# TensorE's dense stretches moved behind key halves and sort keys, and five VectorE blocks rewritten

### Which function is being tuned?

```python
# x: 64 x 256 ids.  Two reversible layers (the first attends over zeros), D=128, 8 heads of 16, 4 hashes:
def lsh_attention(x, Wqk, Wv, Wo, rots):              # qk, v: heads of x @ Wqk, x @ Wv
    rot = jnp.einsum('bhsd,hrdk->bhrsk', qk, rots)    # 4 hashes x 32 rotations
    buckets = jnp.argmax(jnp.concatenate([rot, -rot], -1), -1)
    order = jnp.argsort(buckets, axis=-1)             # chunks of 64 in sorted order
    ...                                               # softmax over own and previous chunk
    return out.mean(over the 4 hashes) @ Wo
y1 = x1 + lsh_attention(layer_norm(x2), ...); y2 = x2 + ffn(layer_norm(y1), ...)
h = (x1 + x2) / 2
h = h + linear_attention(_layernorm(h))               # ReLU q, k, v, no softmax
# product-key experts, on queries q_tok = layernorm(h):
sub_scores = jnp.einsum('nhcf,hcef->nhce', qh, keys)  # 8 heads x 2 halves x 128 keys
s, idx = jax.lax.top_k(sub_scores, 8)
all_scores = s[:, :, 0, :, None] + s[:, :, 1, None, :]; all_idx = idx0 * 128 + idx1
best_s, best_pos = jax.lax.top_k(all_scores, 8)
indices = take_along_axis(all_idx, best_pos)          # 64 experts a token, of 16384
x = gelu(einsum('nd,nhkd->nhk', q_tok, w_down_embed[indices]))
out = einsum('nhk,nhkd->nd', x * softmax(best_s), w_up_embed[indices])
return h + out
```

### Which lines change?

- TensorE: `dense_up` runs whole at the end of `head`, behind the key halves (it was cut in two, the second half behind `token_mix`). The sort keys are turned before the first four pieces of `dense_down`, not behind them. The last four pieces of `dense_down` are spread over `head`, two of them behind `chunks`. `scores` is cut in two around `mixed(10)`; ScalarE's `dense_acts` is cut accordingly.
- `hot`: the one-hots are laid out with the eight picks of a batch innermost, so that the operand that was repeated along the innermost dimension is repeated along the middle one; `spread` reads them with a stride of eight elements.
- `thresholds`: six bits instead of fourteen; `places` finds the last eight in one pass with a running sum (scan).
- `pick` and `attention_mean`: sums over hashes and chunks as additions of halves, not reductions; one product for both tiles.
- `mark`: both tiles at once in `head`, sums as additions of halves; the expert numbers of both tiles are handed to GpSimd at the end of `head` (the second tile's were handed over in `tail`, behind `dotted(10)`). `gate(k, p, 0)` moves behind the first two picks.

```diff
@@ TensorE
-            def dense_up(k, p, which):
+            def dense_up(k, p):
                 it = 2 * k + p
-                for n in which:
-                    if n == 0:
-                        pe.wait_ge(gated.sem, gated.at(it, BATCHES))
+                pe.wait_ge(gated.sem, gated.at(it, BATCHES))
+                for n in range(PIECES):
                     w = piece(k, p, PIECES + n)
...
@@ TensorE head
-                if dense:
-                    dense_down(k, p, range(PIECES // 2, PIECES))
                 mixed(1)
+                if dense:
+                    dense_down(k, p, range(4, 6))
                 mixed(2)
                 if tower:
                     chunks(it + 1)
                 if dense:
+                    dense_down(k, p, range(6, PIECES))
+                if tower:
+                    attend(it + 1, range(0, 2))
+                if dense:
                     dense_gates(k, p, 0)
-                if tower:
-                    attend(it + 1, range(0, 2))
...
                 if dense:
-                    dense_up(k, p, range(0, PIECES // 2))
+                    dense_up(k, p)
@@ TensorE tail
                 if tower:
                     token_mix(it + 2)
-                if dense:
-                    dense_up(k, p, range(PIECES // 2, PIECES))
...
                 mixed(9)
+                if tower:
+                    scores(it + 2, range(0, 4))
                 mixed(10)
                 if tower:
-                    scores(it + 2)
+                    scores(it + 2, range(4, HEADS))
                 mixed(11)
+                if tower:
+                    turn_sort_keys(it + 2)
                 if coming:
-                    dense_down(*after, range(0, PIECES // 2), first=first)
-                if tower:
-                    turn_sort_keys(it + 2)
+                    dense_down(*after, range(0, 4), first=first)
@@ ScalarE spread
-                    ins = act.activation(gate_second[:, b % 2, q, :], hot_second[:, q, :], ACT.Copy,
+                    ins = act.activation(gate_second[:, b % 2, q, :], hot_second[:, :, q], ACT.Copy,
@@ ScalarE head
-                    dense_acts(k, p, range(PIECES, 2 * PIECES))
+                    dense_acts(k, p, range(8, 12))
                     spread(k, p, 0)
                 scaled_rows(2)
                 bent(3)
                 if dense:
+                    dense_acts(k, p, range(12, 2 * PIECES))
                     spread(k, p, 1)
@@ VectorE thresholds, places
-                if bits[-1] == 0:
-                    dve.tensor_scalar(reached[:, :], keys, probe[:, 0:1], None, ALU.is_ge).then_inc(reached_ready.sem, 1)
+            def places(it):
+                keys = ps_tr[0:3 * ORDERS, 0:SEQ]
+                rank = cst[0:3 * ORDERS, C_RANK:C_RANK + 1]
+                dve.scalar_tensor_tensor(below[:, :], keys, 1.0 / SEQ, probe[:, 0:1].to_broadcast([3 * ORDERS, SEQ]),
+                                         ALU.mult, ALU.is_lt, accum_out=count[:, :])
+                step(dve.tensor_scalar(upper[:, :], probe[:, :], 1.0, float(SEQ), ALU.add, ALU.mult))
+                dve.tensor_tensor(lower[:, :], count[:, :], rank, ALU.subtract)
+                step(dve.scalar_tensor_tensor(inside[:, :], keys, upper[:, 0:1], below[:, :], ALU.is_lt, ALU.subtract))
+                step(dve.tensor_tensor_scan(below[:, :], inside[:, :], zero_col[:, 0:1].to_broadcast([3 * ORDERS, SEQ]), lower[:, 0:1], ALU.add, ALU.add))
+                step(dve.scalar_tensor_tensor(inside[:, :], below[:, :], 0.0, inside[:, :], ALU.is_gt, ALU.mult))
+                dve.scalar_tensor_tensor(reached[:, :], keys, upper[:, 0:1], inside[:, :], ALU.is_ge, ALU.add).then_inc(reached_ready.sem, 1)
@@ VectorE pick
-                for t in range(TILES):
-                    ins = dve.tensor_tensor(picked[:, head % 2, t, :, :], pv_bank(head, t)[:, 0:MASKED].rearrange("p (c v) -> p c v", v=VC),
...
-                step(ins.then_inc(pv_taken.sem, 1))
-                dve.tensor_reduce(hashed[:, head, :, :],
-                                  picked[:, head % 2, :, :, :].rearrange("p t (r c) v -> p (t r) v c", r=HASHES), AX_X, ALU.add)
+                now = picked[:, head % 2, :, :, :]
+                step(dve.tensor_tensor(now, ps_wide[head % 2][:, :].rearrange("p (t x) -> p t x", t=TILES)[:, :, 0:MASKED].rearrange("p t (c v) -> p t c v", v=VC),
...
+                four = now.rearrange("p t (r c) v -> p (t r) c v", r=HASHES)
+                step(dve.tensor_tensor(four[:, :, 0:2, :], four[:, :, 0:2, :], four[:, :, 2:4, :], ALU.add))
+                dve.tensor_tensor(hashed[:, head, :, :], four[:, :, 0, :], four[:, :, 1, :], ALU.add)
@@ VectorE mark
-            def mark(t):
-                n = slice(HEADS * t, HEADS * (t + 1))
...
-                step(dve.tensor_reduce(expert[:, :], choice.rearrange("p c n -> p n c"), AX_X, ALU.add))
+            def mark():
+                n = TILES * HEADS
...
+                step(dve.tensor_tensor(choice[:, 0:10, :], choice[:, 0:10, :], choice[:, 10:20, :], ALU.add))
+                step(dve.tensor_tensor(choice[:, 0:5, :], choice[:, 0:5, :], choice[:, 5:10, :], ALU.add))
+                step(dve.tensor_tensor(choice[:, 0:2, :], choice[:, 0:2, :], choice[:, 2:4, :], ALU.add))
+                step(dve.tensor_tensor(choice[:, 0, :], choice[:, 0, :], choice[:, 1, :], ALU.add))
+                step(dve.tensor_tensor(expert[:, :], choice[:, 0, :], choice[:, 4, :], ALU.add))
@@ VectorE hot
-                dve.tensor_tensor(hot_second[:, :, :], numbered[:, :].unsqueeze(1).to_broadcast([P, BATCH, P]),
-                                  pick_i[:, 1, q].unsqueeze(2).to_broadcast([P, BATCH, P]), ALU.is_equal)
...
+                dve.tensor_tensor(hot_second[:, :, :], numbered[:, :, :],
+                                  pick_i[:, 1, q].unsqueeze(1).to_broadcast([P, P, BATCH]), ALU.is_equal)
...
@@ VectorE head
-                    mark(0)
-                    sum_numbers()
+                    mark()
                     if p == 1:
+                        hand_over_numbers(1, 0)
                         hand_over_picks()
                     else:
-                        hand_over_numbers(1)
+                        hand_over_numbers(0, 1)
+                        hand_over_numbers(1, 2)
```

More of the change, by code:

```diff
@@ L45 @@
 KEY_BITS = 14
+PLACE_BITS = 8
 LN_EPS = 1e-5
@@ L126, in build @@
         bq3 = sb("bq3", [P, HEADS, 3])
-        cand = sb("cand", [P, CAND, ROWS], BF16)
+        cand = sb("cand", [P, CAND, 2 * TOPK], BF16)
         prio = sb("prio", [P, ROTS], BF16)
@@ L156, in build @@
         lower = sb("lower", [3 * ORDERS, 1])
+        upper = sb("upper", [3 * ORDERS, 1])
+        zero_col = sb("zero_col", [3 * ORDERS, 1])
         probe = sb("probe", [3 * ORDERS, 1])
@@ L159, in build @@
         seen = sb("seen", [P, TILES, ORDERS, CHUNKS])
+        inside = own[0:3 * ORDERS, :, :, :].rearrange("p t o c -> p (t o c)")
         below = seen[0:3 * ORDERS, :, :, :].rearrange("p t o c -> p (t o c)")
@@ L183, in build @@
         best_p = sb("best_p", [P, TILES * HEADS, TOPK], U32)
-        expert = sb("expert", [P, ROWS])
+        expert = sb("expert", [P, TILES * ROWS])
         best_bf = sb("best_bf", [P, TILES * ROWS], BF16)
@@ L203, in build @@
         pick_gate = sb("pick_gate", [P, P // 2])
-        numbered = sb("numbered", [P, P], BF16)
-        hot_second = sb("hot_second", [P, BATCH, P], BF16)
-        hot_first = sb("hot_first", [P, BATCH, RANGE], BF16)
+        numbered = sb("numbered", [P, P, BATCH], BF16)
+        hot_second = sb("hot_second", [P, P, BATCH], BF16)
+        hot_first = sb("hot_first", [P, RANGE, BATCH], BF16)
         gate_second = sb("gate_second", [P, 2, BATCH, P])
@@ L220, in build @@
         masked_flat = masked_v[:, :, :, :, :].rearrange("p t h c v -> p (t h c v)")
-        choice = masked_flat[:, 0:ROWS * CAND].rearrange("p (c n) -> p c n", c=CAND)
-        is_choice = masked_flat[:, ROWS * CAND:ROWS * CAND * 3 // 2].bitcast(BF16).rearrange("p (c n) -> p c n", c=CAND)
+        choice = masked_flat[:, 0:2 * ROWS * CAND].rearrange("p (c n) -> p c n", c=CAND)
+        is_choice = masked_flat[:, 2 * ROWS * CAND:ROWS * CAND * 3].bitcast(BF16).rearrange("p (c n) -> p c n", c=CAND)
         rot_abs = masked_flat[:, 0:2048].rearrange("p (t o k) -> p t o k", t=TILES, o=ORDERS)
@@ L561, in queries_keys, with scores @@
                     mm.then_inc(rot_in_psum.sem, 1)
[L563 to L566, removed]
+            def scores(it, heads):
+                if heads[0] == 0:
+                    pe.wait_ge(kT_ready.sem, kT_ready.at(it, 1))
+                    pe.wait_ge(abs_taken.sem, abs_taken.at(it, TILES))
+                for n in heads:
                     if n >= 4:
@@ L743, in dense_up @@
                     mm.then_inc(stream_free.sem, 1)
-                if which[-1] == PIECES - 1:
-                    pe.wait_ge(stream_free.sem, stream_free.at(it, 2 * PIECES) + STREAM)
```

(60 more changed lines are left out.)

14 lines of the change are left out of this document (5 added, 9 removed).

### What does the profiler show before the change?

One profiled execution on the slowest core, in us unless ns is written; L12 is line 12 of the kernel. 1 busy time (PEld: TensorE's weight loads), 2 busy tenths in 40 slices (PEclk: granted clock), 3 DMA queues, 4 the chain that ended last, 5 costly groups with the idle time before them and its releaser, 6 DMA issues.

```text
span 12445.5 us, 207619 instructions
## 1 busy us (share of the span) xinstructions
PE 9240.3 (74%) x61134; PEld 7768.1 (62%) x61134; DVE 9345.0 (75%) x39494; ACT 5338.6 (43%) x14826; POOL 6372.1 (51%) x6281
## 2 busy tenths in 40 slices
PE   5777777777777777777777777777777777777776
PEld 3666666666666666666666666666666666666666
DVE  6777777777777778777777787777777777777775
ACT  2444444444444443444434444444444444443444
POOL 1555455554554554545545555455455554554556
PEclk7888888888888888888888888888888888888887
DMA  1334334333343343333433434334334343343334
GB/s 46 108 111 123 102 115 120 103 118 108 107 123 103 114 121 101 116 106 112 123 102 113 118 100 122 104 113 121 103 115 117 106 118 102 115 121 103 114 113 124
DMA packets 469470, 1377.66 MB, mean 111 GB/s; under 512 B 119793, under 2 KB 137970, under 8 KB 468210
## 3 DMA queue, kind: packets, MB, share of 16 engines
q0 software_dynamic: 299584, 816.19, 23.8%
q1 hardware_dynamic: 168626, 546.49, 13.4%
HBM read 1353.82 MB, written 8.39 MB: 109 GB/s over the span
## 4 chain that ended last, share of the span: by engine, by line
PE 42%; DVE 27%; issue 10%; ACT 9%; DVEq 5%; POOL 3%; DMA 3%; SPq 0%; ACTq 0%; POOLq 0%
PE ps_mix L680 9%; PE ps_dense L713 6%; ACT ring L953 5%; PE ps_dense L729 5%; PE ps_dense L741 4%; DVE half_i L1335 4%; DVEq L1097 3%; POOL ring L463 3%; PE ps_wide L525 3%; DVE half_s L1330 2%; PE ps_wide L602 2%; DVE ring L1463 2%; ACT gate_second L973 2%; PE ps_wide L532 2%; DMA ring<-table,x_index 1%
## 5 line engine op out<-in xcount | busy, mean ns | idle before, releaser
L463 POOL DMA_INDIRECT ring<-table,x_index x6144 | 6246.8, 1017 | 5916.5 <-PE ps_mix L680 4093.6
L680 PE MATMUL ps_mix<-ring,cst 128*128 128x128 f32 x12288 | 1921.8, 323 | 665.0 <-ACT ring L953 644.5
L680 PEld LDWEIGHTS ps_mix<-ring,cst 128*128 128x128 f32 x12288 | 1808.7, 233 | 833.4 <-ACT ring L953 710.1
L953 ACT ACTIVATE ring<-ring,value 128x128 f32<-128x128 f32 x6144 | 1871.2, 388 | 679.8 <-DVE value L1470 670.6
L1463 DVE SCALAR_TENSOR_TENSOR ring<-ring,x_expert 128x128 f32<-128x128 f32 x6144 | 1368.3, 286 | 153.5 <-DMA ring<-table,x_index 143.6
L729 PE MATMUL ps_dense<-one_first,gate_second 64*128 64x64 f32 x16384 | 1159.1, 298 | 265.4 <-DVE acts L1442 241.3
L729 PEld LDWEIGHTS ps_dense<-one_first,gate_second 64*128 64x128 f32 x16384 | 1084.9, 209 | 412.7 <-issue 217.2
L713 PE MATMUL ps_dense<-zT,stream 128*128 128x128 f32 x8192 | 1135.8, 297 | 204.6 <-PE ps_dense L713 101.4
L973 ACT ACTIVATE gate_second<-hot_second,pick_gate 128x128 f32<-128x128 bf16 x4096 | 1245.0, 388 | 0.0
L713 PEld LDWEIGHTS ps_dense<-zT,stream 128*128 128x128 f32 x8192 | 1053.7, 208 | 285.5 <-ACT acts L962 179.5
L602 PE MATMUL ps_wide<-masked_v,weights 128*128 128x272 f32 x4096 | 1136.4, 437 | 70.1 <-DVE masked_v L1268 67.4
(11 more groups left out here) (227 smaller groups left out, 14096.2 us busy)
## 6 DMA issues: line engine op xcount, KB each, us to landing
stream<-downT SPq DMA_DIRECT2D x512, 512.0 KB, 4.9
stream<-up SPq DMA_DIRECT2D x512, 512.0 KB, 5.5
ring<-table,x_index POOLq DMA_INDIRECT x6144, 2.8
out<-out_rows SPq DMA_DIRECT2D x128, 64.0 KB, 2.8
emb_rows<-emb,ids_now POOLq DMA_INDIRECT x128, 3.3
w_sb<-w POOLq DMA_DIRECT2D x2, 512.0 KB, 6.0
acts<-wq POOLq DMA_DIRECT2D x1, 512.0 KB, 7.9
acts<-keysT POOLq DMA_DIRECT2D x1, 512.0 KB, 8.6
```

Of the source, the lines that this page charges most:

```text
L463: pool.indirect_dma_start(out=ring[:, n % RING, s, :, :].rearrange("p a d -> p (a d)"), out_offset=None, in_=table, in_offset=bass.Indirec ...
L680: mm = pe.matmul(ps_mix[:, slot_of(n), :], ident, ring[:, n % RING, s, 1, :], start=(part == 0 and s == 0), stop=(part == STEPS // SLOTS - ...
L953: ins = act.activation(ring[:, n % RING, s, 1, :], ring[:, n % RING, s, 1, :], ACT.Copy, scale=value[:, n % RING, s:s + 1])
```

### What were the times without the change?

| what | us |
|---|---|
| time, median of 3 (lowest, highest) | 12467.56 (12455.59, 12470.83) |
| profiled execution, its own time / span | 12447.26 / 12445.5 |
| TensorE / VectorE / ScalarE / GpSimd busy | 9240.3 (74%) / 9345.0 (75%) / 5338.6 (43%) / 6372.1 (51%) |
| mean granted TensorE clock | 0.833 |
| chain that ended last | PE 42%, DVE 27%, issue 10%, ACT 9%, DVEq 5%, POOL 3%, DMA 3% |

### What was expected?

No single engine was taken as the bound: VectorE during picks and ranking, TensorE's order elsewhere. Terms reaching the end gave 17 us, taken as 15 of 188 for overlap, times 64 or 960 us: 11,500 us, between 11,100 and 11,980.

### Faster or slower?

Run time went up by 5.6%.

The changed kernel takes 13164.35 us (median of 3, 13157.56 to 13166.68) against 12467.56 us: ratio 1.056, interval 1.0536 to 1.0584. It is 697 us slower, or 10.9 us for each of the 64 sequences.

The account below looks back on a forecast made before the run.

Parts of the forecast that it names:

- 17 us less a sequence: VectorE's work per sequence: one-hots 6.4 us, picks 3.5, threshold search 5, marks 1.5 and mean 0.7 less, together 17 us.
- the way to a slower kernel: ScalarE reading the one-hots eight elements apart at half speed: some 30 us more per sequence, near 12,900 us; slower had 0.06.
- reach the end: The part of VectorE's savings that shortens the whole sequence: 17 us, taken as 15 us of 188 for overlap.
- now fills TensorE's slack: `dense_up` under the ranking of the keys: about 3 of the 3.4 us that VectorE waits for it reach the end.
- 5 us: Where the picks run, with VectorE busy 18.45 of 19.00 us: 5 us a sequence reach the end.
- 4 us before `chunks`, and 4 of the 8.2 us wait for the sort keys: Two savings at the end: 4 us from shorter search and pieces moved behind it, about 4 from VectorE's wait for turned keys.
- About 3 us from gathers that can start earlier: Gathers of rows: an earlier start was to bring about 3 us a sequence to the end.
- Marking both tiles adds 3.4 us: Both tiles marked ahead of the next embedding, in a full stretch of VectorE: a cost of 3.4 us against the savings.

### Why was the prediction wrong?

The forecast was 11,500 us, 8% faster, with 0.06 for slower; the kernel became 5.6% slower. What it said of VectorE's own work was near the mark: 17 us less a sequence, where VectorE's busy time fell by 14.5 us. Two steps failed. The sum put the new price of ScalarE's read of the one-hots at nothing and kept it for the way to a slower kernel; it is the main cause of the loss. And the step from VectorE's savings to the end (17 us of them "reach the end") did not hold: the waits that went came back elsewhere, and `dense_up` as one stretch added one of its own.

**The main cause: ScalarE reads the rearranged one-hots eight elements apart.** One activation of 128 elements went from 388 to 512 ns and one of 512 elements from 625 to 1121 ns, 11.9 us a sequence. With the read made straight and nothing else changed (the values then stand in the wrong places, the amount of work is the same) the kernel took 12808.41 us, half of the loss. With the one-hots' layout undone (and `dense_up` cut in both) it went from 12872.05 to 12438.1 us, 3.5% of the 5.6%. The forecast had this mechanism as the way to a slower kernel, at 30 us a sequence, and gave a slower kernel 0.06 in all. The read cost 40% of that and was still enough, because ScalarE's `spread` sits between VectorE's `hot` and TensorE's `dense_gates`, with other work of ScalarE behind it: the stretch from the last one-hot to the last gate took 10.3 and 10.0 us (first and second sequence of a pair) in place of 7.0 and 6.9, and 7.5 and 6.8 us with the straight read; TensorE's wait for `spread` went from 20.2 to 120.3 us and back to 20.4. VectorE's six microseconds a sequence were bought with twelve of ScalarE's, on the same chain.

VectorE's own wait for `spread`, which rose from 29.9 to 528.6 us, looks like the same thing and mostly is not: it stays at 417.6 us with the straight read and at 386.7 with the old layout. By the trace it stands almost whole ahead of the second batch's one-hot, once a sequence. The one-hots have a single buffer, so VectorE must wait until the first `spread` has read them, and that one stands in ScalarE's program behind pieces of `dense_down` that the change moved behind a mix on TensorE; ScalarE's wait for all such pieces rose from 696.2 to 1265.4 us and stays at 1282.8 with the straight read. No run puts the pieces alone back, so what this wait costs at the end is not shown.

The Trainium skill, "Advanced Engine Details and Errata", section "SBUF Cachelines", says that the memory has 16-byte lines, that at least two hits on a line are needed to hide its latency, and that reading another line on every access costs extra. The trace agrees: eight bf16 elements are 16 bytes, and both shapes cost the same more per element, 124/128 and 496/512 ns, or 0.97 ns.

**`dense_up` as one stretch: "now fills TensorE's slack" held for one sequence of a pair only.** For the first the time from the embedding to the queries fell from 26.0 to 23.5 us. For the second it rose from 32.0 to 40.0, as the last four of the eight pieces of `up` that `dense_up` reads are queued behind a store whose data VectorE makes after the next embedding; before, TensorE did `token_mix` between the two halves of `dense_up` and met that wait later. TensorE's wait for these pieces went from 117.6 to 686.1 us. With `dense_up` cut in two again the kernel took 12872.05 us (2.2% won); with the pieces queued ahead of the store 12701.16 us (3.6% won, part of it a wait that the kernel before has too). The forecast read VectorE's wait for `dense_up` ahead of the dense tile's result rows (219.0 us) as one to be removed, and never asked what the pieces themselves wait for: the order of the queue's own program. That wait did go (13.7 us), and a longer one came earlier in the chain.

**Where the picks run, VectorE was 97% busy, and "5 us" of the work taken out was to reach the end.** The work fell, 1.47 us a pick for 1.94, but the stretch from the masked values to the end of the picks went from 26.4 and 26.6 to 27.2 and 27.3 us (first and second sequence of a pair). TensorE had been busy 16.00 of the 19.00 us there, and its waits took over: the picks wait 317.8 us for TensorE's products (62.2 before), the gates 215.9 us (50.3). Even with ScalarE's read straight the stretch is only 0.4 us shorter than in the kernel before.

**"4 us before `chunks`, and 4 of the 8.2 us wait for the sort keys": both were saved and both were lost again.** VectorE's wait for the turned keys went from 522.1 to 1.5 us, and the search has six bits for fourteen. Yet the time from the last sort key to `chunks`, VectorE's next step after the search, is 39.7 and 39.5 us, for 37.3 and 39.1. What ends that stretch is another chain, here in the chain that ended last of the changed kernel (start us, us, what):

```profile
6116.40 0.95 POOL ring L467
6117.66 5.28 DMA ring<-table,x_index
6122.96 0.79 DVE ring L1484 x7
6125.32 2.15 ACT ring L958 x7
6127.51 3.52 PE ps_mix L685 x16
6131.03 1.80 PE ps_dense L718 x16
6133.10 2.06 PE ps_dense L718 x16
6135.68 1.10 ACT one_first L976
6136.78 1.69 ACT gate_second L978 x5
...
6140.04 2.34 ACT ring L958 x8
6142.43 3.79 PE ps_mix L685 x16
6146.22 0.69 PE ps_tr L592 x4
```

Gathered rows, dots, ScalarE's scaling, the mix on TensorE, two pieces of `dense_down`, a `spread`, another scaling and mix, and only then `chunks`' product (L592), because TensorE's program has it there. VectorE arrives earlier and waits for the gathered rows instead (586.1 us for 143.6). With the old one-hots and `dense_up` cut in two (12438.1 us) this stayed so: VectorE still has 548 us less work than before the change and waits 565.7 us for gathered rows, and the end moves by 0.14%.

**"About 3 us from gathers that can start earlier" rested on no wait.** Before the change GpSimd waited once in the whole run for an index (123.0 us, at the start) and 4093.6 us for free places in the ring, which the mix gives back. These rows hold no wait that earlier numbers could shorten.

**"Marking both tiles adds 3.4 us" was right for that stretch:** 3.45 and 3.47 us a sequence. At the end it counts for little: with the marks split again the kernel won 0.2% only (13129.89 us), since the store's data then came later in a pair's second sequence and the wait for the pieces grew, from 686.1 to 736.6 us.

With the straight read (and so wrong gates in the dense tile), the pieces ahead of the store and the split marks together the kernel took 12281.46 us, 1.4% less than before the change. That is not the worth of VectorE's savings: a pair of sequences is 5.0 us shorter there, and the stretch from the embedding to the queries in the second sequence alone is 5.3 us shorter; that stretch holds the wait behind the store, which the kernel before has too. No run has the reordered queue in the kernel before, so what VectorE's savings alone are worth is not shown; in no run did anything near the 8% of the forecast reach the end. How far the 3.5% of the old one-hots exceeds the 2.8% of the straight read because the two were measured with `dense_up` cut and whole, and how far because the new form has other costs, stays open too. TensorE's clock may be part of it: its mean rose from 0.819 to 0.836 with the layout undone, where TensorE's busy time fell by 159.0 us, and from 0.813 to 0.816 with the straight read, where it fell by 19.8 us.

### What carries over to other kernels?

When a layout is turned so that the writer runs at a better rate, price the reader too, on whatever engine it is: here 6.4 us saved on the writer cost 11.9 us on the reader, one link further down the same chain. Before work of an in-order engine is moved forward, follow each thing it waits for back to the program that issues it; a load that is queued behind a store waits for whatever makes the store's data. And a stretch in which one engine is 97% busy need not give back what that engine saves, as the next-busiest engine or the next chain takes over: look at the others' busy time in the same window, and at what ends the stretch, before counting the saving. Last, a wait that appears beside a change need not come from the part that one suspects: VectorE's wait for ScalarE rose from 29.9 to 528.6 us, and 417.6 us were still there with the suspected read made straight.

### What did the runs show of the hardware?

The stride on ScalarE was dear: 0.97 ns more per element in both shapes, where the straight read costs (625 - 388)/(512 - 128) = 0.62 ns per element beyond its fixed part. VectorE's compare of 1024 bf16 elements went from 1220 to 687 ns when the operand that had stood still along the innermost dimension was repeated along the middle one instead (the other operand, a repeated row before, was stored in full). The Trainium skill, "VectorE: DVE Perf Modes", section "What auto-detection actually checks", asks for 16-bit operands of unit step for the doubled rate; the trace agrees, as a repeated innermost element has no such step.
